# Where the first layer's expert outputs are added: four of eight blocks moved from GpSimd to TensorE and ScalarE

### Which function is being tuned?

```python
xn = _layernorm(x)
x = x + _L0_attn_ref(xn, ...) + _L0_ffn_ref(xn, ...)   # 16 heads of 8, attended among themselves in each token
xn = _layernorm(x)                                     # 8 experts, each token uses 2
x = x + _L1_attn_ref(xn, ...) + _L1_ffn_ref(xn, ...)   # gated convolution of 128 taps; 8 experts, top 2
```

### What was edited?

GpSimd adds blocks 0 and 1 only. For blocks 2 to 5 TensorE multiplies the rows and both outputs with the identity matrix and sums them in a PSUM bank, half a block (4 groups, 512 columns) at a time, and ScalarE copies the bank to X. In the programs of both engines these halves stand at the ends of the last four steps of the layer 0 loop (b = 32 to 35), two in each, so that they lie between the last heads. VectorE, the stores of X and TensorE's layer 1 wait for the new semaphore; blocks 6 and 7 stay with VectorE.

```diff
-ADD_POOL = 6
+ADD_POOL = 2
+ADD_PE = (2, 3, 4, 5)
+COMBINED = 8 - len(ADD_PE)
...
+        def add_bank(n):
+
+            return (psH[0], psH[1], psH[2], psT)[n % 4]
...
+            def store_added(n):
+                act.wait_ge(s_addps, n + 1)
+                j = 8 * ADD_PE[n // 2] + 4 * (n % 2)
+                act.copy(X[:, j:j + 4, :].rearrange("p a d -> p (a d)"), add_bank(n)[:, :]).then_inc(s_addx, 1)
...
                     if c == max(len(tiles), 3) - 1 and 3 <= b < NPAIR + 3:
                         pair_heads(b - 3)
+                    if c == max(len(tiles), 3) - 1 and b >= NPAIR:
+                        for n in range(2):
+                            store_added(2 * (b - NPAIR) + n)
...
                 if layer == 1:
+                    pe.wait_ge(s_addx, 2 * len(ADD_PE))
...
+            def add_outputs(n):
+                i, h = ADD_PE[n // 2], n % 2
+                if n == 0:
+                    pe.wait_ge(s_gelu, NF)
+                    pe.wait_ge(s_xsT, NF)
+                if h == 0:
+                    pe.wait_ge(s_yl[i], 16)
+                    pe.wait_ge(s_xup, 4 * i + 4)
+                wait(pe, s_addx, n - 3)
+                out = add_bank(n)[:, :].rearrange("p (k d) -> p k d", k=4)
+                y = outputs(0, i)[:, 4 * h:4 * h + 4, :]
+                pe.matmul(out, ident, X[:, 8 * i + 4 * h:8 * i + 4 * h + 4, :], start=True, stop=False)
+                pe.matmul(out, ident, y[:, :, D:2 * D], start=False, stop=False)
+                pe.matmul(out, ident, y[:, :, 0:D], start=False, stop=True).then_inc(s_addps, 1)
...
                     if c == max(len(tiles), 3) - 1 and 3 <= b < NPAIR + 3:
                         heads_T(b - 3)
+                    if c == max(len(tiles), 3) - 1 and b >= NPAIR:
+                        for n in range(2):
+                            add_outputs(2 * (b - NPAIR) + n)
...
                 for i in (2 * q, 2 * q + 1):
-                    if i < ADD_POOL:
+                    if i in ADD_PE:
+                        dve.wait_ge(s_addx, 2 * ADD_PE.index(i) + 2)
+                    elif i < ADD_POOL:
                         dve.wait_ge(s_comb, i + 1)
                     else:
                         combine(0, X, i)
```

More of the change, by code:

```diff
@@ L270, in mixed_layers @@
         s_comb = sem("combined")
+        s_addps = sem("block_halves_added_psum")
+        s_addx = sem("block_halves_added")
         s_resst = sem("x1_stored")
@@ L407, in store_out @@
                 sp.wait_ge(s_oev, 2 * i + 2)
-                sp.wait_ge(s_comb, 8 + i + 1)
+                sp.wait_ge(s_comb, COMBINED + i + 1)
                 k, b0 = i // 4, (i % 4) * 8
@@ L420, in load_outputs @@
                         sp.wait_ge(s_wd, NF1)
-                    wait(sp, s_comb, 8 + i - 3 if layer == 1 and i >= 4 else 0)
+                    wait(sp, s_comb, COMBINED + i - 3 if layer == 1 and i >= 4 else 0)
                     sp.dma_start(outputs(layer, i).rearrange("p c n -> p (c n)"),
@@ L441, in _ @@
             for i in range(8):
-                sp.wait_ge(s_comb, i + 1)
+                if i in ADD_PE:
+                    sp.wait_ge(s_addx, 2 * ADD_PE.index(i) + 2)
+                else:
+                    sp.wait_ge(s_comb, i + 1 if i < ADD_POOL else i + 1 - len(ADD_PE))
                 sp.dma_start(res_d[:, i * 1024:(i + 1) * 1024], X2[:, i * 1024:(i + 1) * 1024]).then_inc(s_resst, 16)
@@ L751, in _ @@
             act.activation(lg, lg, ACT.Exp).then_inc(s_ex, 1)
-            act.wait_ge(s_comb, 8)
+            act.wait_ge(s_comb, COMBINED)
             for u in range(NT // 2):
@@ L1304, in combine @@
                 dve.tensor_tensor(dv, dv, y[:, :, 0:D], ALU.add).then_inc(s_comb, 1)
-                dve.wait_ge(s_comb, 8 * layer + i + 1)
+                dve.wait_ge(s_comb, COMBINED + i + 1 if layer else i + 1 - len(ADD_PE))
             dve.memset(ones[:, :], 1.0)
```

### What did one profiled run look like?

The page is one execution under the profiler, slowest core; times in us unless marked ns, Lnnn a source line. Parts: engine busy times, 40 slices in busy tenths (PEclk is TensorE's granted clock), DMA queues, the critical chain, the costliest instruction groups (busy, mean ns, idle before and its releaser), DMA issues. The chain is left out here.

```text
span 1199.5 us, 21003 instructions
## 1 busy us (share of the span) xinstructions
PE 1015.5 (85%) x7025; PEld 881.2 (73%) x7025; DVE 946.0 (79%) x1636; ACT 543.9 (45%) x1511; POOL 788.7 (66%) x685
## 2 busy tenths in 40 slices
PE   5636777798999999999834699988989999999994
PEld 4612333367888888888724599988889999999994
DVE  7777999999999999999999874111268887778848
ACT  1301111157888787888714583000045555555541
POOL 4147766658888888888878357777636665656640
PEclk9868777899999999999956989999999999999998
DMA  9923233325565565665372033999912222442239
GB/s 290 377 83 133 91 127 126 116 69 157 172 189 168 173 175 171 178 185 173 93 293 106 36 102 102 322 292 378 347 51 66 70 68 65 124 148 68 66 116 343
DMA packets 119884, 192.20 MB, mean 160 GB/s; under 512 B 16426, under 2 KB 88190, under 8 KB 117730
## 3 DMA queue, kind: packets, MB, share of 16 engines
q1 hardware_dynamic: 100896, 154.30, 40.4%
q0 software_dynamic: 17408, 35.32, 8.0%
q10 hardware_dynamic: 1474, 1.24, 0.4%
HBM read 123.77 MB, written 67.03 MB: 159 GB/s over the span
## 5 line engine op out<-in xcount | busy, mean ns | idle before, releaser
L560 POOL DMA_INDIRECT y_tok<-FF,yidx x278 | 306.2, 1102 | 164.6 <-DVE FF L1440 103.3
L552 POOL DMA_INDIRECT sorted_x<-XN,idx x256 | 247.7, 967 | 99.1 <-issue 79.1
L887 PE MATMUL ps<-FF 128*128 128x128 f32 x1680 | 204.7, 275 | 0.0
L887 PEld LDWEIGHTS ps<-FF 128*128 128x128 f32 x1680 | 195.8, 192 | 12.0 <-issue 9.0
L344 POOL TENSOR_TENSOR BG<-TPB 128x2048 f32<-128x2048 f32 (+1 forms) x42 | 160.9, 3858 | 14.1 <-DVE BG L1268 13.7
L918 PE MATMUL ps<-BG,cst 128*128 128x512 f32 x176 | 106.8, 775 | 47.9 <-DVE BG L1242 47.9
L1277 DVE TENSOR_TENSOR BG<-ps,TPB 128x1024 f32<-128x1024 f32 x128 | 147.3, 1212 | 0.0
L1286 DVE TENSOR_REDUCE BG<-BG 128x256 f32<-128x4096 f32 x32 | 139.4, 4358 | 0.0
L869 PE MATMUL ps<-FF 128*128 128x256 f32 x568 | 134.5, 380 | 0.0
L918 PEld LDWEIGHTS ps<-BG,cst 128*128 128x128 f32 x176 | 43.2, 252 | 106.3 <-issue 55.3
L631 ACT ACTIVATE FF<-ps,FF 128x256 f32<-128x256 f32 x284 | 114.9, 479 | 7.3 <-PE ps L869 7.0
(11 more groups left out here) (229 smaller groups left out, 2106.2 us busy)
## 6 DMA issues: line engine op xcount, KB each, us to landing
FF<-in_moe SPq DMA_DIRECT2D x71, 514.0 KB
TPB<-in_kpad SPq DMA_DIRECT2D x22, 1024.0 KB, 8.0
sorted_x<-TPB SPq DMA_DIRECT2D x36, 520.0 KB, 4.3
FF<-sorted_x SPq DMA_DIRECT2D x135, 130.0 KB, 2.2
BG<-y_tok SPq DMA_DIRECT2D x12, 1024.0 KB, 9.9
FF<-in_kpad SPq DMA_DIRECT2D x10, 1024.0 KB, 8.0
y_tok<-FF,yidx POOLq DMA_INDIRECT x278
xt_d<-BG SPq DMA_DIRECT2D x16, 256.0 KB, 4.0
```

The costliest lines, as they stand in the source:

```text
L552: pool.indirect_dma_start(sorted_x[layer], bass.IndirectOffsetOnAxis(ap=idx[:, k, j:j + 1], axis=0), XN[:, j, :], None).then_inc(s_sc[part ...
L560: pool.indirect_dma_start(y_d[layer], bass.IndirectOffsetOnAxis(ap=yidx[:, G % 4, r:r + 1], axis=0), ys[:, G % 4, r * D:(r + 1) * D], None ...
L887: t = pe.matmul(psY[:, r * P:(r + 1) * P], hT[:, G % 2, m, r * P:(r + 1) * P], (wc[:, G % 4, :] if layer == 0 else block_weights(f, r))[:, ...
```

### What were the times without the change?

| what | value |
|---|---|
| time of the profiled execution, and its span | 1201.37 us, 1199.5 us |
| TensorE, VectorE, ScalarE, GpSimd busy | 85%, 79%, 45%, 66% |
| loads of the expert outputs issued | 607.6 to 611.3 us |
| GpSimd's first add begins, after 6.19 us idle until the load's end | 612.43 us |
| GpSimd's twelve adds, 128x1024 each | 2.33 to 2.41 us each, to 641.0 us |
| last heads' output written to X by ScalarE | 627.89 us, 0.37 us |
| ScalarE's table load for the square root | 628.28 us, 1.28 us |
| first square root, after 6.72 us idle until VectorE's variance | 636.29 us |
| first transposes of layer 1 on TensorE (low clock until about 648) | 643.09 us |

### Faster or slower?

Run time went up by 0.83%.

The changed kernel takes 1206.52 us (median of 18 runs) against 1196.84 us before (18 runs): ratio 1.0083, 95% interval 1.0067 to 1.01, or 8.0 to 12.0 us slower. The prediction was 1204.5 us, range 1198 to 1213.

The account below looks back on a forecast made before the run. The first shift vector bounds the stage: identity adds of 23.3 us plus about 5 for heads delay ScalarE's square root, making the shift 8 us late; about 0.7 returns. Expected +7.5 us: 1204.5 us, range 1198 to 1213.

Parts of the forecast that it names:

- What bounds the stage: After the last expert tile: the first quarter's shift vector, ready at 641.07 us, is the one way out; delay reaches the end whole.
- What the change takes away: VectorE before the first shift: GpSimd's adds beside it cost about 12 us; ending them near 622 makes VectorE ready near 630.
- What it adds: TensorE's identity adds ahead of ScalarE's square root: one half block at 5.1 us and seven at 2.6 make 23.3 us.
- The last heads and their exchanges with ScalarE: TensorE, among the identity adds: these add about 5 us, so TensorE ends near 646 us.
- 8 us late: First shift of layer 1: square root at 648 us, shift at 649.5 us, 8 us late.
- The step that missed: TensorE's first transposes of layer 1: met at full clock, which returns about 0.7 us.
- the forecast of 7.5 us: Whole kernel: expected net slowdown of 7.5 us, from the 8 us late shift less about 0.7 us returned.
- The other side: Rival: adds fit beside the heads, ScalarE free by 630, VectorE's 11 us come home: 1186 us; faster by over 1%: 0.04.
- a clock that stays at half: Case for TensorE's identity adds: at the half clock they take 41 us and the end is near 1217 us.

### Why was the prediction right, and where its terms were off?

The kernel became 9.7 us slower (1196.84 to 1206.52 us, interval 8.0 to 12.0), and 7.4 us of this arise between the loads of the expert outputs and layer 1's first row indices. There the identity adds of blocks 2 to 5 occupy TensorE, with the last heads between them, from 615.7 to 643.1 us; ScalarE's write-backs (the copies of the sums to X) follow them in program order, and layer 1's layer norm stands behind: VectorE, ready at 625 us, idles 20.44 us for a square root that ScalarE reaches only after the last write-back. With one more identity pass in each half block (512 columns, three passes in the changed kernel) that idle time grew by 6.8 us for 6.9 us of passes. With only blocks 2 and 3 on TensorE it fell to 10.31 us and the kernel took 1198.83 us.

- **What bounds the stage.** The prediction took the first shift vector as the one way out, with any delay reaching the end whole. Right: from the loads' issue the first shift moved by 7.3 us and the first row indices by 7.4.
- **What the change takes away.** It expected VectorE, freed of GpSimd's adds, to be ready near 630 us. Right: with GpSimd's share cut to two blocks and no identity adds the first shift came 21.5 us after the loads' issue, 11.9 us sooner than before, which is 629.1 us in the times of the kernel before; that kernel took 1191.0 us. One small VectorE operation of the variance went from 2.26 to 0.18 us. The Trainium skill, page "SBUF — State Buffer", section "SBUF: two separate sides", says that VectorE and GpSimd share a port pair, which one instruction locks to its end while the other blocks, and that VectorE needs it where an instruction has two inputs in SBUF or runs in a two-port mode. The trace agrees: the operation of 2.26 us has two such inputs and ended at 633.81 us, and GpSimd's add beside it ended at 633.78.
- **What it adds.** It priced a half block at 2.6 us at the full clock (measured 2.58) and the first at 5.1 at the half clock (4.31, as the clock rose within it). The last heads and their exchanges with ScalarE were to add about 5 us: from the first pass to the end of the last are 27.4 us, of which 22.4 are adds, and 5.0 are left. The shift was to come 8 us late (7.3).
- **The step that missed.** It counted 0.7 us back because TensorE would meet the first transposes at the full clock. But TensorE waits 5.35 us for the square root, the shift and ScalarE's gate rows, the granted clock falls to 0.50 meanwhile, and the transposes take 1.09 and 1.06 us as before (1.08 and 1.06). First shift to second shift is 8.79 us in both kernels (641.07 to 649.86 us, 646.47 to 655.26): nothing came back. That the forecast of 7.5 us and the 7.4 of this stage lie so close is in part luck: the square root came about 1 us sooner than reckoned, which made up for the 0.7 that did not return.
- **The other side.** That the adds would fit beside the heads and ScalarE be free by 630 us was given little, rightly: the longer adds moved the first shift by all but 0.1 of their 6.9 us. For a clock that stays at half the prediction named 1217 us; by its own terms it is about 1222, as 41 us of adds are 17.7 more than 23.3. The clock rose, so nothing hung on it.
- **What stays open.** The stage explains 7.4 of the 9.7 us. From the first indices to the end, the six profiled executions took 493.5 to 503.2 us in no order that follows the change (501.1 before, 503.2 changed, 497.4 with the extra passes), so the other 2 us are not located.

The place of the square root in ScalarE's program was not the whole of it. With it moved ahead of half of the write-backs the first shift came 13.6 us sooner, but the second only 3.1 and the first indices 3.8, and the kernel took 1202.33 us.

### What carries over to other kernels?

An engine's idle time is free only up to the first step in its program that the path needs: before moving work to it, ask which of its later instructions others wait for, and what the new work puts ahead of them. Here VectorE idled 20 us to be spared about 10 us of work: with the same four blocks added by VectorE itself, in the quarter that needs them, the kernel took 1191.0 us. Taking work from an engine that slows another can be the whole gain, so time that part alone before choosing who is to do the work.

### What did the runs show of the hardware?

The clock fell within a short wait. In the kernel whose square root stands ahead of half of the write-backs TensorE was busy to 644.5 us and waited 2.31 us, and its next transposes ran at the half clock. The stretches of that kernel (busy us of TensorE, its weight loads, VectorE, ScalarE and GpSimd, then granted clock, DMA share, GB/s):

```profile
640.00:644.50 4.50, 4.48 (x11) 1.71 (x9) 0.40 (x3) 0.58 (x1) 1.10 (x3) 1.00 0.23 96
644.50:646.80 2.30, 0.01 (x1) 0.04 (x1) 0.00 (x0) 2.28 (x6) 0.00 (x0) 0.94 0.38 155
646.80:649.00 2.20, 2.20 (x9) 1.82 (x10) 0.00 (x0) 2.09 (x6) 0.00 (x0) 0.50 0.19 76
```

The granted clock is 0.94 in the wait and 0.50 after it, so here the last adds, which ran at 1.00, did not leave the full clock to the work that followed them.

GpSimd and VectorE slow each other both ways. VectorE's operation of 16 columns that took 2.26 us in the kernel before (631.55 to 633.81 us), and 0.18 where GpSimd was not adding, ran beside this add:

```profile
631.45 2.33 POOL L581 TENSOR_TENSOR X<-X,BG 128x1024 f32<-128x1024 f32 x1
```

GpSimd's normalising of the first 16 groups took 7.28 us in the changed kernel, and 11.15 us in the kernel without identity adds, where VectorE's adds ran beside it; it was off the path there, as GpSimd then waited 2.45 us for the next shift.
